# Folding the affine parts of two norms into the weights and biases behind them

## The chip, the cores and the metric

One core of a Trainium2 chip runs the whole program. The metric is device time in microseconds for one execution.

## What is computed

An audio tower over 8 batches of 750 tokens by 192 channels, all in fp32: a depthwise and a pointwise convolution with ReLU and max pooling to 375 tokens, a 2D Fourier transform and a norm; then an attention over tokens with residual; then a block with routed attention and a feed-forward part. Five norms occur. Cut to what matters here:

```python
h = h + _L0_attn_ref(_layernorm(h), ...)                  # second norm, no factor
h = h + _L0_ffn_ref(_layernorm(h), g1, b1, g2, b2, ...)

def _L0_ffn_ref(hidden_states, ...):
    normed = _ln(hidden_states, g1, b1)                   # third norm (with the plain one before it)
    scores = sigmoid(normed @ Wr + br)                    # 15% lowest scores are routed to attention
    q, kk, v = normed @ Wq + bq, normed @ Wk + bk, normed @ Wv + bv
    attn_out = softmax(q kk / sqrt(dh)) v @ Wo + bo
    pooled = sum(scores / (sum(scores) + 1e-6) * normed)
    mix_out = (normed + scores * pooled) @ Wm + bm
    h = hidden_states + where(routed, attn_out, mix_out)
    n2 = _ln(h, g2, b2)                                   # fifth norm
    return h + gelu(n2 @ W1 + bf1) @ W2 + bf2
```

`_ln(x, g, b)` is `(x - mean) * rsqrt(var + eps) * g + b`, with g and b of 192 channels.

## The kernel before

Tokens lie on partitions, as 3 tiles (`T`) of 125 (`P`); channels as 2 tiles (`CT`) of 96 (`C`); the 768 inner columns as 6 (`IT`) of 128. Each engine has its own program, a list of calls written out by hand in a function `step(p, q, r, w)`; a semaphore with a count for each batch links them. A step works on four batches at once: the front part of batch p (convolution to the first residual), the middle part (routed block) of the batch before it, q, the feed-forward part of the one before that, r, and the depthwise convolution of the batch that comes next, w. `pipeline` runs steps 0, 1 and 2, a loop over four more, and three closing steps. Engines take their calls in order, so a call that waits holds everything listed behind it on that engine.

The third norm (lines 517 to 542, VectorE) adds the attention's output to `res`, takes mean and variance, and lets GpSimd raise the variances to the power -0.5 (`power`, L799, for the two nested norms at once). While GpSimd works, L534 writes (res - mean) * g1 into `nr`; when the powers are there (`rs3`), `third_norm_end` with L541 writes nr * rs + b1. The subtraction L687 of the feed-forward input `n2T` stands between. TensorE's `routed_input` waits for `nr` (`nr_done`) and transposes it (L1046); keys, values, the scores and the routing follow from there. The fifth norm (659 to 682) does the same with L674 and L681 for `n2`, which TensorE's `forward_input` transposes behind `token_out` (L1138). `rows` holds eight vectors, each repeated on 125 partitions; g1, b1, g2 and b2 are four of them.

GpSimd runs, beside the powers, three adds in each step: L811 (`res` plus the attention's bias), L829 (`res_f`) and L834 (`res_q`). In step 0 it also splits the weights of the keys, values, mix and the feed-forward input into a high and a low part (`split_weight`, lines 785 to 790): one cast (L788) and one subtraction (L790) for each of `w_1`, `w_k`, `w_v` and `w_mp`, behind the add L811. `w_qkv32` is a view of `probsT`, and holds `w_qkv` first and `w_1` later.

The front part of step 0 has, in order, on TensorE: `qkv`, `token_logits` (L1119), `spread` (L1130), `token_out` (L1138). On VectorE: two pieces of the depthwise convolution of batch 1 (L369, L372), `token_norms`, two more taps, `token_max`, `token_softmax` (which ends with `pi_parts`, L485), `token_products` (L492 and the reduction L500, six times), `scaled_weights` (`natt`, L514), two more taps, `third_norm`. On ScalarE: `squares` (L878, L879), `token_exp`, `scaled_weights` (L890).

In the middle part TensorE's `pooled_row` multiplies the pooled token with Wm (L1191); ScalarE puts the result into a row of `w_m` and `w_mp` (L926, L928).

Of the kernel before, what the change touches and what calls it, by code (L numbers as in the profile page):

```python
# [6 lines left out]
P, T = 125, 3  # L7
# [27 lines left out]
def audio_tower(nc, dram, out):  # L35
# [3 lines left out]
    with ExitStack() as ctx:  # L39
# [13 lines left out]
        rows = sb("rows_sb", [P, 8, D])  # L53
# [79 lines left out]
        pl_row = sb("pl_row", [1, D])  # L133
# [43 lines left out]
        split = signal("split")  # L177
        dw_done = signal("dw_done", CT * (K))
# [17 lines left out]
        z_done, nrt_done, nr_done = signal("z_done", T), signal("nrt_done", T), signal("nr_done", T)  # L196
# [22 lines left out]
        n2t_done, n2_done = signal("n2t_done", T), signal("n2_done", T)  # L219
# [13 lines left out]
        def pieces(dst, name, cols=slice(None)):  # L233
# [12 lines left out]
                 + pieces(rows, "rows", slice(2, 8)))  # L246
        rests = [x for dst, name in (
            (w_out, "w_out"), (w_k32, "w_k"), (w_v32, "w_v"), (w_m, "w_m"), (w_2, "w_2"), (w_q, "w_q"), (w_o, "w_o"),
            (b_k, "b_k"), (q_mask, "q_mask"), (parity, "parity"), (pair, "pair"), (fold, "fold"), (later, "later"), (slot, "slot"), (b_1, "b_1"),
# [84 lines left out]
        def _(dve):  # L334
# [152 lines left out]

            def token_products(b, j0, j1):

                for j in range(j0, j1):  # L490
                    dve.wait_ge(*pib_ready.of(b, j + 1))
                    dve.tensor_tensor(u[:, j, :], w_s[:, j, :], xb[:, j % 2, 0:NE], ALU.mult).then_inc(u_done.sem, 1)  # L492
                    if j > 0:
                        dots_of(b, j - 1)
                if j1 == IT:
                    dots_of(b, IT - 1)
# [20 lines left out]
            def third_norm(b):  # L517
# [12 lines left out]
                dve.tensor_scalar(ve34[:, 1, :], var, 1 + EPS, EPS * EPS, ALU.mult, ALU.add).then_inc(ve3.sem, 1)  # L530
                if not first(b):
                    dve.wait_ge(*ns_ready.before(b))
                for t in range(T):
                    dve.scalar_tensor_tensor(out=nr[:, t, 0:D], in0=res[:, t, :], scalar=ln3[1][:, t, 0:1], in1=rows[:, 3, :],  # L534
                                             op0=ALU.subtract, op1=ALU.mult).then_inc(nrt_done.sem, 1)

            def third_norm_end(b):
                dve.wait_ge(*rs3.of(b))
# [54 lines left out]
            def pooled_tokens(b):  # L593
                dve.wait_ge(*pl_ready.of(b))
                dve.tensor_scalar(pl_s[:], zb[0:1, 1, D + 1:D + 2], 1e-6, None, ALU.add).then_inc(pl_steps.sem, 1)
                dve.wait_ge(*pl_steps.of(b, 1))
                dve.reciprocal(pl_r[:], pl_s[:]).then_inc(pl_steps.sem, 1)
                dve.wait_ge(*pl_steps.of(b, 2))
                if not first(b):
                    dve.wait_ge(*pl_turned.before(b))  # L600
                dve.tensor_scalar(pl_row[:], zb[0:1, 1, 0:D], pl_r[:], None, ALU.mult).then_inc(pl_steps.sem, 1)
# [57 lines left out]
            def fifth_norm(b):  # L659
# [10 lines left out]
                plus_eps(ln5, ve5)  # L670
                if not first(b):
# [5 lines left out]
            def fifth_norm_end(b):  # L677
                dve.wait_ge(*rs5.of(b))
# [18 lines left out]
            def step(p, q, r, w):  # L697
# [48 lines left out]
                if front:  # L746
                    token_softmax(p)
                    token_products(p, 0, 3)
# [27 lines left out]
        def _(pool):  # L776
# [24 lines left out]
            def step(p, q, r, w):  # L801
# [28 lines left out]
                if p is not None:  # L830
# [3 lines left out]
                    pool.tensor_tensor(res_q[:], res[:], rows[:, 7:8, :].to_broadcast([P, T, D]), ALU.add).then_inc(hz_done.sem, 1)  # L834
# [4 lines left out]
        def _(act):  # L839
# [45 lines left out]
            def scaled_weights(b):  # L885
# [5 lines left out]
                ins.then_inc(woa_act_done.sem, 1)  # L891

# [88 lines left out]
            def step(p, q, r, w):  # L981
# [46 lines left out]
                if front:  # L1028
                    token_exp(p)
                if middle:  # L1030
# [9 lines left out]
        def _(pe):  # L1040
# [80 lines left out]

            def spread(b, j):
# [195 lines left out]
            def step(p, q, r, w):  # L1318
# [50 lines left out]
                if front:  # L1369
                    token_logits(p)  # L1370
                if middle:
# [114 lines left out]
```

## Time and profile before

| | us |
|---|---|
| three timed runs | 647.49, 654.38, 654.84 (median 654.38) |
| the profiled execution | 647.86 |
| its span, from the first instruction to the last | 646.0 |

### The profile page before, as it was taken

What the parts mean: (1) busy time and instruction counts of PE and PEld (TensorE: products, weight loads), DVE (VectorE), ACT (ScalarE), POOL (GpSimd) and SP (SyncE); (2) the same over time, 40 slices, a digit from 0 to 9 for tenths busy, and PEclk for the clock granted to TensorE, in tenths of its full rate; (3) what the DMA queues carried; (4) which work ended last, traced back from release to release, by engine and by line L of the source; (5) the groups of instructions that cost most, each with busy time, mean ns of one, the idle gap of its engine ahead of it and who ended that gap; (6) DMA issues with size and microseconds to landing.
All of it is one profiled execution on the core that took longest, in us unless ns stands there. A gap on an engine that the chain in (4) does not pass through costs nothing.

```text
span 646.0 us, 9489 instructions
## 1 busy us (share of the span) xinstructions
PE 547.0 (85%) x3344; PEld 449.4 (70%) x3344; DVE 450.1 (70%) x1234; ACT 231.0 (36%) x614; POOL 94.4 (15%) x76
## 2 busy tenths in 40 slices
PE   1447398979999999999999999999989998787976
PEld 1326176758777878777877787788768777775765
DVE  5738868576878887789778887788778564824130
ACT  0014113440357035712581158125721564124311
POOL 5318010100210021002100301030103010200010
PEclk9987589576999999999999999999999999959689
DMA  8240010010000000010001000100000000000000
GB/s 209 75 124 1 0 36 2 1 36 1 1 1 24 15 19 1 2 36 18 0 0 36 18 0 0 36 18 0 0 0 19 2 0 1 19 0 2 1 18 18
DMA packets 8212, 12.73 MB, mean 20 GB/s; under 512 B 1891, under 2 KB 6717, under 8 KB 8184
## 3 DMA queue, kind: packets, MB, share of 16 engines
q1 hardware_dynamic: 8184, 12.37, 7.2%
q8 instruction: 16, 0.26, 0.2%
q14 instruction: 12, 0.10, 0.1%
HBM read 10.07 MB, written 2.30 MB: 19 GB/s over the span
## 4 chain that ended last, share of the span: by engine, by line
PE 58%; DVE 23%; ACT 11%; issue 6%; DMA 1%; POOL 1%; DVEq 0%; ACTq 0%; SPq 0%
PE xb L1138 8%; PE yb L1054 8%; PE zb L1054 7%; PE yb L1314 7%; PE xb L1084 5%; ACT probs L952 3%; PE xb L1093 3%; ACT w_sq L879 2%; DVE dw L390 2%; DVE nr L541 2%; PE zb L1284 2%; ACT w_s L878 2%; DVE st L343 2%; PE zb L1211 2%; ACT probsT L957 2%
## 5 line engine op out<-in xcount | busy, mean ns | idle before, releaser
L799 POOL TENSOR_TENSOR rs<-ve,half 125x3 f32<-125x3 f32 (+1 forms) x32 | 33.6, 1049 | 510.2 <-DVE ve L355 442.3
L372 DVE SCALAR_TENSOR_TENSOR dw<-x_in,w_dw_sb,dw 96x750 f32<-96x750 f32 x84 | 81.0, 1013 | 0.2
L1054 PE MATMUL yb<-n2T,w_sb 96*128 96x376 f32 x288 | 63.3, 366 | 5.5 <-DVE n2T L687 5.0
L1054 PE MATMUL xb<-xhT,w_qkv_sb 96*128 96x376 f32 x288 | 63.7, 367 | 4.8 <-DVE xhT L452 3.4
L1314 PE MATMUL yb<-w_sb,gelu 128*125 128x192 f32 x288 | 57.4, 344 | 6.3 <-ACT probs L952 5.7
L1054 PEld LDWEIGHTS xb<-xhT,w_qkv_sb 96*128 96x128 f32 x288 | 52.4, 205 | 11.3 <-DVE xhT L452 6.8
L1054 PEld LDWEIGHTS yb<-n2T,w_sb 96*128 96x128 f32 x288 | 52.8, 205 | 8.2 <-DVE n2T L687 5.5
L1314 PEld LDWEIGHTS yb<-w_sb,gelu 128*125 128x125 f32 x288 | 47.7, 193 | 12.7 <-ACT probs L952 7.1
L1138 PE MATMUL xb<-scratch,w_sq 128*125 128x192 f32 x288 | 52.7, 346 | 4.1 <-ACT scratch L890 4.1
L1138 PEld LDWEIGHTS xb<-scratch,w_sq 128*125 128x125 f32 x288 | 51.3, 202 | 4.9 <-DVE scratch L514 4.5
L957 ACT ACTIVATE probsT<-zb 125x384 f32<-125x384 f32 x48 | 26.5, 552 | 27.5 <-PE zb L1248 27.5
L1084 PE MATMUL xb<-dft_n_sb,pooled_h 125*96 125x376 f32 x96 | 33.6, 502 | 0.9 <-DVE pooled_h L401 0.9
L492 DVE TENSOR_TENSOR w_sq<-w_s,xb 128x376 f32<-128x376 f32 x48 | 25.2, 538 | 10.9 <-PE xb L1130 10.9
L979 ACT ACTIVATE gelu<-yb,b_sb 128x375 f32<-128x375 f32 x48 | 26.7, 571 | 14.8 <-PE yb L1054 13.4
L1248 PEld LDWEIGHTS zb<-ident_sb,probs 128*125 128x125 f32 x144 | 23.0, 206 | 12.9 <-issue 10.6
L1074 PE MATMUL xb<-w_pw_sb,dw 97*125 97x192 f32 x64 | 17.9, 364 | 15.1 <-DVE dw L390 14.6
L1130 PE MATMUL xb<-pi_parts,head_sel_sb 128*128 128x376 f32 x48 | 19.0, 452 | 13.7 <-DVE pi_parts L485 12.9
L890 ACT ACTIVATE scratch<-w_out_sb,natt 128x192 f32<-128x192 f32 x24 | 9.2, 445 | 58.3 <-DVE natt L512 58.3
L1248 PE MATMUL zb<-ident_sb,probs 128*125 128x128 f32 x144 | 28.2, 310 | 2.0 <-ACT probs L952 2.0
L973 ACT ACTIVATE n2T<-zb 96x750 fp32r<-96x750 f32 x8 | 6.3, 792 | 63.4 <-PE zb L1046 63.4
L878 ACT ACTIVATE w_s<-xb 128x375 f32<-128x375 f32 x48 | 25.5, 531 | 6.0 <-PE xb L1054 5.7
L1084 PEld LDWEIGHTS xb<-dft_n_sb,pooled_h 125*96 125x96 f32 x96 | 15.6, 170 | 15.8 <-issue 14.4
(186 smaller groups left out, 1142.8 us busy)
## 6 DMA issues: line engine op xcount, KB each, us to landing
x_in<-in_x SPq DMA_DIRECT2D x8, 567.0 KB, 4.3
out<-res_f SPq DMA_DIRECT2D x8, 281.2 KB
probsT<-in_w_qkv SPq DMA_DIRECT2D x1, 576.0 KB, 7.0
w_out_sb<-in_w_out SPq DMA_DIRECT2D x1, 576.0 KB
w_sb<-in_w SPq DMA_DIRECT2D x1, 576.0 KB
probsT<-in_w SPq DMA_DIRECT2D x1, 576.0 KB, 4.5
rows_sb<-in_rows SPq DMA_DIRECT2D x1, 504.0 KB
dft_n_sb<-in_dft_n SPq DMA_DIRECT2D x1, 493.5 KB
```

The source lines that it names most:

```text
L372: ins = dve.scalar_tensor_tensor(out=dw[0:C, c, :], in0=src, scalar=w_dw[:, c, k:k + 1], in1=dw[0:C, c, :], op0=ALU.mult, op1=ALU.add)
L492: dve.tensor_tensor(u[:, j, :], w_s[:, j, :], xb[:, j % 2, 0:NE], ALU.mult).then_inc(u_done.sem, 1)
L799: pool.tensor_tensor(out_[:], in_[:], half3[:] if len(in_.shape) == 3 else half3[:, 0, :], ALU.pow).then_inc(rs.sem, 1)
L878: act.activation(w_s[:, j, 0:N], xb[:, j % 2, 0:N], ACT.Copy)
L952: act.activation(probs[:, j, 0:N], score_bank(j)[:, 0:N], ACT.Exp, bias=nmax[:, j:j + 1], accum_out=psum_p[:, j:j + 1]).then_inc(prob_done ...
L957: act.activation(probsT[:, j, :, :], zb[0:P, 2 + j % 2, 0:T * 128].rearrange("p (t q) -> p t q", q=128), ACT.Copy).then_inc(prT_done.sem, 1)
L979: act.activation(gelu[:, j, 0:N], yb[:, j % 2, 0:N], ACT.Gelu, bias=b_1[:, j:j + 1]).then_inc(gelu_done.sem, 1)
L1054: ins = mm(o, a[:, k], b[:, l], start=start and k + l == 0, stop=stop and k == 1)
L1084: ins = mm(xb[0:C, c, 0:2 * KF], pooled_h[:, t, chan(c)], dft_n[:, t, :], start=(t == 0), stop=(t == T - 1))
L1138: ins = mm(o, u[:, j, tok(t)], w_oa[:, j, :], start=(j == 0), stop=(j == IT - 1))
L1248: ins = pe.transpose(zb[0:P, 2 + j % 2, 128 * t:128 * t + 128], probs[:, j, tok(t)], ident[:])
L1314: ins = mm(o, gelu[:, j, tok(t)], w_2[:, j, :], start=(j == 0), stop=(j == IT - 1))
```

## The change

`affine` holds g1, b1, g2, b2 by channel, on the 96 partitions of the weights' rows. In step 0, once: TensorE multiplies b1 with Wk, with Wv (and Wr), with Wq and with Wm, and b2 with W1 (`norm_shifts`, behind `token_logits`); VectorE adds these to the biases (`norm_shifts`, between `token_softmax` and `token_products`); ScalarE scales the rows of W1 by g2 and of Wk, Wv, Wm and Wq by g1, and keeps b1 Wm in `b_mix` (`norm_factors`, behind `token_exp`). GpSimd's four splits wait for these steps. The norms become one `tensor_scalar` pass each, (x - mean) * rs, in the `_end` functions. The pooled row takes b1 Wm times the sum of the pooling weights by one more product in each batch, for which `pl_row` gets two more columns. `result(r, 0)` is called between the two halves of the fifth norm.

```diff
-        rows = sb("rows_sb", [P, 8, D])
+        rows = sb("rows_sb", [P, 4, D])
+        affine = sb("affine_sb", [C, 4, CT])
+        b_mix = sb("b_mix", [1, D])
...
-                 + pieces(rows, "rows", slice(2, 8)))
+                 + pieces(rows, "rows", slice(2, 4)))
...
@@ VectorE
+            def norm_shifts():
+                dve.wait_ge(shift_ready.sem, 1)
+                dve.tensor_tensor(b_k[:], zb[0:C, 0, 0:CT], b_k[:], ALU.add)
+                dve.tensor_tensor(b_1[:], zb[:, 0, CT:CT + IT], b_1[:], ALU.add)
+                for k, w in ((1, w_v32), (2, w_q), (3, w_m)):
+                    ins = dve.tensor_tensor(w[C:C + 1, 0, :], zb[C:C + 1, k, 0:w.shape[2]], w[C:C + 1, 0, :], ALU.add)
+                ins.then_inc(bias_done.sem, 1)
...
-                if not first(b):
-                    dve.wait_ge(*ns_ready.before(b))
-                for t in range(T):
-                    dve.scalar_tensor_tensor(out=nr[:, t, 0:D], in0=res[:, t, :], scalar=ln3[1][:, t, 0:1], in1=rows[:, 3, :],
-                                             op0=ALU.subtract, op1=ALU.mult).then_inc(nrt_done.sem, 1)
 
             def third_norm_end(b):
                 dve.wait_ge(*rs3.of(b))
-                for t in range(T):
-                    dve.wait_ge(*nrt_done.of(b, t + 1))
-                    dve.scalar_tensor_tensor(out=nr[:, t, 0:D], in0=nr[:, t, 0:D], scalar=rs34[:, 1, t:t + 1], in1=rows[:, 4, :],
-                                             op0=ALU.mult, op1=ALU.add).then_inc(nr_done.sem, 1)
+                if not first(b):
+                    dve.wait_ge(*ns_ready.before(b))
+                for t in range(T):
+                    ins = dve.tensor_scalar(nr[:, t, 0:D], res[:, t, :], ln3[1][:, t, 0:1], rs34[:, 1, t:t + 1],
+                                            ALU.subtract, ALU.mult)
+                ins.then_inc(nr_done.sem, 1)
...
-                dve.tensor_scalar(pl_row[:], zb[0:1, 1, 0:D], pl_r[:], None, ALU.mult).then_inc(pl_steps.sem, 1)
+                dve.tensor_scalar(pl_row[:], zb[0:1, 1, 0:D + 2], pl_r[:], None, ALU.mult).then_inc(pl_steps.sem, 1)
...
-                for t in range(T):
-                    dve.scalar_tensor_tensor(out=n2[:, t, :], in0=h2[:, t, :], scalar=ln5[1][:, t, 0:1], in1=rows[:, 5, :],
-                                             op0=ALU.subtract, op1=ALU.mult).then_inc(n2t_done.sem, 1)
 
             def fifth_norm_end(b):
                 dve.wait_ge(*rs5.of(b))
-                for t in range(T):
-                    dve.wait_ge(*n2t_done.of(b, t + 1))
-                    dve.scalar_tensor_tensor(out=n2[:, t, :], in0=n2[:, t, :], scalar=ln5[3][:, t:t + 1], in1=rows[:, 6, :],
-                                             op0=ALU.mult, op1=ALU.add).then_inc(n2_done.sem, 1)
+                if not first(b):
+                    dve.wait_ge(*n2T_ready.before(b))
+                for t in range(T):
+                    ins = dve.tensor_scalar(n2[:, t, :], h2[:, t, :], ln5[1][:, t, 0:1], ln5[3][:, t:t + 1], ALU.subtract, ALU.mult)
+                ins.then_inc(n2_done.sem, 1)
...
                     token_softmax(p)
+                    if first(p):
+                        norm_shifts()
                     token_products(p, 0, 3)
...
                     fifth_norm(q)
+                if last:
+                    result(r, 0)
+                if middle:
                     fifth_norm_end(q)
                 if last:
-                    result(r, 0)
                     result(r, 1)
@@ GpSimd
                 if first(p):
-                    pool.wait_ge(rest_in.sem, REST)
-                    pool.wait_ge(w_1_in.sem, 16)
+                    pool.wait_ge(scaled_done.sem, 1)
                     split_weight(1, w_1, w_qkv32)
+                    pool.wait_ge(scaled_done.sem, 5)
+                    pool.wait_ge(bias_done.sem, 1)
                     split_weight(2, w_k, w_k32)
@@ ScalarE
+            def norm_factors():
+                act.wait_ge(shift_ready.sem, 1)
+                act.activation(b_mix[:], zb[0:1, 1, 0:D], ACT.Copy)
+                for w, n in ((w_qkv32, 2), (w_k32, 0), (w_v32[0:C], 0), (w_m[0:C], 0), (w_q[0:C], 0)):
+                    for c in range(CT):
+                        ins = act.activation(w[:, c, :], w[:, c, :], ACT.Copy, scale=affine[:, n, c:c + 1])
+                    ins.then_inc(scaled_done.sem, 1)
@@ TensorE
+            def norm_shifts():
+
+                pe.wait_ge(rest_in.sem, REST)
+                pe.wait_ge(w_1_in.sem, 16)
+                for k in range(CT):
+                    for c in range(CT):
+                        mm(zb[0:C, 0, k:k + 1], w_k32[:, c, chan(k)], affine[:, 1, c:c + 1], start=(c == 0), stop=(c == 1))
+                for j in range(IT):
+                    for c in range(CT):
+                        mm(zb[:, 0, CT + j:CT + j + 1], w_qkv32[:, c, 128 * j:128 * j + 128], affine[:, 3, c:c + 1],
+                           start=(c == 0), stop=(c == 1))
+                for k, w, p0 in ((1, w_v32, C), (2, w_q, C), (3, w_m, C), (1, w_m, 0)):
+                    for c in range(CT):
+                        ins = mm(zb[p0:p0 + 1, k, 0:w.shape[2]], affine[:, 1, c:c + 1], w[0:C, c, :], start=(c == 0), stop=(c == 1))
+                ins.then_inc(shift_ready.sem, 1)
...
-                    ins = mm(zb[0:1, 1, 64:64 + D], pl[:, c:c + 1], w_m[0:C, c, :], start=(c == 0), stop=(c == 1))
-                ins.then_inc(pwm_ready.sem, 1)
+                    mm(zb[0:1, 1, 64:64 + D], pl[:, c:c + 1], w_m[0:C, c, :], start=(c == 0), stop=False)
+                mm(zb[0:1, 1, 64:64 + D], pl_row[:, D + 1:D + 2], b_mix[:], start=False, stop=True).then_inc(pwm_ready.sem, 1)
...
                 if front:
                     token_logits(p)
+                if first(p):
+                    norm_shifts()
```

## Rows read from the trace of the kernel before

**Rows 1.** The page: busy time, share of the span and instructions of each engine.

```profile
PE 547.0 (85%) x3344; PEld 449.4 (70%) x3344; DVE 450.1 (70%) x1234; ACT 231.0 (36%) x614; POOL 94.4 (15%) x76
```

**Rows 2.** Groups by line, TensorE: count | busy us, mean ns | idle before, releaser.

```profile
L1046 PE MATMUL zb<-ident_sb,nr 125*96 125x125 f32 x48 | 7.4, 295 | 9.8 <-DVE nr L541 9.8
L1046 PE MATMUL zb<-ident_sb,n 125*96 125x125 f32 x48 | 6.5, 270 | 2.8 <-DVE n L681 2.8
```

**Rows 3.** Timeline around the third norm, in the loop: start, duration, engine, line, instruction.

```profile
295.97 1.42 POOL L799 TENSOR_TENSOR rs<-ve,half 125x6 f32<-125x6 f32 x1 [5.61 <-DVE ve L530]
296.79 0.93 DVE L687 TENSOR_TENSOR n2T<-zb,n2T 96x750 fp32r<-96x750 f32 x1
297.37 1.42 POOL L829 TENSOR_TENSOR res_f<-res_q,h 125x576 f32<-125x576 f32 x1
297.63 3.25 DVE L541 SCALAR_TENSOR_TENSOR nr<-nr,rs,rows_sb 125x192 f32<-125x192 f32 x3
298.93 1.41 POOL L834 TENSOR_TENSOR res_q<-res,rows_sb 125x576 f32<-125x576 f32 x1
...
300.94 0.84 PE L1046 MATMUL zb<-ident_sb,nr 125*96 125x125 f32 x6 [1.32 <-DVE nr L541]
```

**Rows 4.** Groups by line, VectorE, shapes apart.

```profile
L541 DVE SCALAR_TENSOR_TENSOR nr<-nr,rs,rows_sb 125x192 f32<-125x192 f32 x24 | 25.0, 1093 | 0.6 <-POOL rs L799 0.6
...
L674 DVE SCALAR_TENSOR_TENSOR n<-h,ag,rows_sb 125x192 f32<-125x192 f32 x24 | 8.6, 414 | 0.0
...
L445 DVE TENSOR_SCALAR even<-res,ag,rs 125x192 f32<-125x192 f32 x24 | 7.7, 376 | 3.6 <-POOL rs L799 3.6
```

**Rows 5.** Timeline, GpSimd's first and last split; depthwise passes in steps 0 and 1.

```profile
50.39 1.46 POOL L788 CAST w_sb<-probsT 96x1536 fp32r<-96x1536 f32 x1
...
61.45 1.56 POOL L790 TENSOR_TENSOR w_mp<-w_m_sb,w_mp 97x384 fp32r<-97x384 f32 x1
...
51.97 4.61 DVE L369 TENSOR_SCALAR dw<-x_in,w_dw_sb 96x750 f32<-96x750 f32 x2
56.51 5.65 DVE L372 SCALAR_TENSOR_TENSOR dw<-x_in,w_dw_sb,dw 96x750 f32<-96x750 f32 x4
...
96.69 1.24 DVE L369 TENSOR_SCALAR dw<-x_in,w_dw_sb 96x750 f32<-96x750 f32 x2
97.84 3.72 DVE L372 SCALAR_TENSOR_TENSOR dw<-x_in,w_dw_sb,dw 96x750 f32<-96x750 f32 x4
```

**Rows 6.** Chain that ended last: small products, at the lower and the full clock.

```profile
143.53 0.59 PE zb L1264 x4
...
253.54 0.74 PE zb L1191 x4
```

**Rows 7.** Timeline of step 0, ScalarE, TensorE and VectorE, in order of time.

```profile
61.93 0.20 ACT L879 ACTIVATION_READ_ACCUMULATOR w_sq<-xb 128x1 f32 x1
...
63.98 2.22 PE L1119 MATMUL xb<-w_sq,rhead 128*32 128x375 f32 x12 [2.83 <-DVE rhead L464]
...
70.45 0.61 DVE L485 SCALAR_TENSOR_TENSOR pi_parts<-pi_high,low_rows_sb,pi 128x376 fp32r<-128x376 f32 x1
71.90 1.00 DVE L492 TENSOR_TENSOR w_sq<-w_s,xb 128x376 f32<-128x376 f32 x2 [0.84 <-PE xb L1130]
...
79.63 8.73 PE L1138 MATMUL xb<-scratch,w_sq 128*125 128x192 f32 x36 [4.14 <-ACT scratch L890]
```

**Rows 8.** Stretches of step 0: length, busy time of five engines, PEclk, DMA.

```profile
66.50:71.00 4.50, 0.00 (x0) 0.00 (x0) 3.66 (x9) 0.66 (x2) 0.00 (x0) 0.50 0.00 0
...
84.00:86.00 2.00, 2.00 (x11) 2.00 (x10) 0.00 (x0) 0.00 (x0) 0.00 (x0) 0.75 0.80 239
```

**Rows 9.** The page's costliest groups: a ScalarE pass of 750 columns.

```profile
L973 ACT ACTIVATE n2T<-zb 96x750 fp32r<-96x750 f32 x8 | 6.3, 792 | 63.4 <-PE zb L1046 63.4
```

**Rows 10.** Timeline at the third norm of step 0, GpSimd and VectorE.

```profile
91.79 1.41 POOL L834 TENSOR_TENSOR res_q<-res,rows_sb 125x576 f32<-125x576 f32 x1
...
91.85 2.22 DVE L541 SCALAR_TENSOR_TENSOR nr<-nr,rs,rows_sb 125x192 f32<-125x192 f32 x3 [0.58 <-POOL rs L799]
```

More of the change, by code:

```diff
@@ L132, in audio_tower @@
         pl_r = sb("pl_r", [1, 1])
-        pl_row = sb("pl_row", [1, D])
+        pl_row = sb("pl_row", [1, D + 2])
         pl = sb("pl", [C, CT])
@@ L177, in audio_tower @@
         split = signal("split")
+        shift_ready, scaled_done, bias_done = signal("shift_ready"), signal("scaled_done"), signal("bias_done")
         dw_done = signal("dw_done", CT * (K))
@@ L195, in audio_tower @@
         bn3, ag3, ve3, rs3 = signal("bn3"), signal("ag3"), signal("ve3"), signal("rs3")
-        z_done, nrt_done, nr_done = signal("z_done", T), signal("nrt_done", T), signal("nr_done", T)
+        z_done, nr_done = signal("z_done", T), signal("nr_done")
         nT_ready, nT_high, nT_done = signal("nT_ready"), signal("nT_high"), signal("nT_done")
@@ L218, in audio_tower @@
         bn5, ag5, ve5, rs5 = signal("bn5"), signal("ag5"), signal("ve5"), signal("rs5")
-        n2t_done, n2_done = signal("n2t_done", T), signal("n2_done", T)
+        n2_done = signal("n2_done")
         n2T_ready, n2T_high, n2T_done = signal("n2T_ready"), signal("n2T_high"), signal("n2T_done")
@@ L245, in audio_tower @@
         heads = (pieces(head_mask, "head_mask") + pieces(temp, "temp") + pieces(head_sel32, "head_sel") + pieces(low_rows, "low_rows")
-                 + pieces(rows, "rows", slice(2, 8)))
+                 + pieces(rows, "rows", slice(2, 4)))
         rests = [x for dst, name in (
             (w_out, "w_out"), (w_k32, "w_k"), (w_v32, "w_v"), (w_m, "w_m"), (w_2, "w_2"), (w_q, "w_q"), (w_o, "w_o"),
-            (b_k, "b_k"), (q_mask, "q_mask"), (parity, "parity"), (pair, "pair"), (fold, "fold"), (later, "later"), (slot, "slot"), (b_1, "b_1"),
+            (b_k, "b_k"), (q_mask, "q_mask"), (parity, "parity"), (pair, "pair"), (fold, "fold"), (later, "later"), (slot, "slot"), (b_1, "b_1"), (affine, "affine"),
             (nsT[C:C + 1, 0, :], "ones_q"), (cxT[C:C + 1, 0, :], "ones_q2")) for x in pieces(dst, name)]
@@ L530, in third_norm, with third_norm_end @@
                 dve.tensor_scalar(ve34[:, 1, :], var, 1 + EPS, EPS * EPS, ALU.mult, ALU.add).then_inc(ve3.sem, 1)
+            def third_norm_end(b):
+                dve.wait_ge(*rs3.of(b))
                 if not first(b):
@@ L599, in pooled_tokens @@
                 if not first(b):
-                    dve.wait_ge(*pl_turned.before(b))
-                dve.tensor_scalar(pl_row[:], zb[0:1, 1, 0:D], pl_r[:], None, ALU.mult).then_inc(pl_steps.sem, 1)
+                    dve.wait_ge(*pwm_ready.before(b))
+                dve.tensor_scalar(pl_row[:], zb[0:1, 1, 0:D + 2], pl_r[:], None, ALU.mult).then_inc(pl_steps.sem, 1)
             def pooled_columns(b):
@@ L670, in fifth_norm, with fifth_norm_end @@
                 plus_eps(ln5, ve5)
+            def fifth_norm_end(b):
+                dve.wait_ge(*rs5.of(b))
                 if not first(b):
@@ L833, in step @@
                         pool.wait_ge(*h12_done.before(p))
-                    pool.tensor_tensor(res_q[:], res[:], rows[:, 7:8, :].to_broadcast([P, T, D]), ALU.add).then_inc(hz_done.sem, 1)
+                    pool.tensor_tensor(res_q[:], res[:], rows[:, 3:4, :].to_broadcast([P, T, D]), ALU.add).then_inc(hz_done.sem, 1)
             pipeline(pool, step)
@@ L1029, in step @@
                     token_exp(p)
+                if first(p):
+                    norm_factors()
                 if middle:
@@ L1370, in step @@
                     token_logits(p)
+                if first(p):
+                    norm_shifts()
                 if middle:
@@ L1447 @@
         "dft_d": np.stack([tiles(np.cos(turn_d), C), tiles(-np.sin(turn_d), C)], 1).astype(f),
-        "rows": np.broadcast_to(np.stack([a["L0_tok_gamma"], a["L0_tok_beta"], a["L0_attn_b_out"], a["L0_ffn_g1"], a["L0_ffn_b1"],
-                                          a["L0_ffn_g2"], a["L0_ffn_b2"], a["L0_ffn_bf2"]]), (P, 8, D)),
+        "rows": np.broadcast_to(np.stack([a["L0_tok_gamma"], a["L0_tok_beta"], a["L0_attn_b_out"], a["L0_ffn_bf2"]]), (P, 4, D)),
+        "affine": np.stack([a["L0_ffn_g1"], a["L0_ffn_b1"], a["L0_ffn_g2"], a["L0_ffn_b2"]]).reshape(4, CT, C).transpose(2, 0, 1),
         "ident": np.eye(128, dtype=f),
```

4 lines of the change are left out of this document (removed).

## The prediction

> **What bounds the kernel now.** I read the busy totals first: TensorE is busy 547.0 of 646.0 us and VectorE 450.1 [rows 1], so an instruction less on VectorE is worth something only where TensorE stands still for it. I therefore went to the groups of TensorE's instructions with the idle time in front of them. The transposes of the third norm's output waited 9.8 us for L541 over all eight batches, those of the fifth norm's output 2.8 us for L681 [rows 2]. These 12.6 us are all that faster norms can give where TensorE sets the pace. The timeline of one step of the loop shows why the first wait exists, and that of step 0 what the preparation of the weights runs beside.
>
> **The third norm.** L534 goes, and L541 becomes a `tensor_scalar`. L534's three passes end before `n2T`'s subtraction L687 starts at 296.79; without them L687 can start about 0.9 us earlier. But the last pass waits for GpSimd's power L799, which ends at 295.97 + 1.42 = 297.39 [rows 3], and that start depends on the variance alone, which the change leaves where it is. So removing L534 moves nothing behind it. What remains is the price of the last pass. L541 costs 1093 ns, while the same form in L674 costs 414 ns [rows 4]; its three take 3.25 us in the loop. Beside them GpSimd runs two adds, L829 from 297.37 to 298.79 and L834 from 298.93 to 300.34, and the three end at 300.88, right behind the second add [rows 3]. VectorE is held by GpSimd: one pass gets through in the gap between the adds, two wait for the second. Does a one-source `tensor_scalar` escape that? In step 0 the `tensor_scalar` L369 needs 4.61 us for two beside GpSimd's split of the weights and 1.24 us for two where GpSimd is idle [rows 5]. It is held like the two-source form. GpSimd's adds wait for nothing that the change moves, so the new passes end where the old ones did, less the difference of their own lengths: 0.038 us each by 414 against 376 ns [rows 4], and a little overlap, for the two that come after the second add. I take 0.15 us a step; 0 is the lower end. The upper end is the whole wait of 1.32 us a step (9.8 in all), if all three passes got in ahead of the first add. For eight steps: -1.2 us, between 0 and -9.8.
>
> The Trainium skill (SBUF — State Buffer, "SBUF: two separate sides") gives a reason: VectorE and GpSimd share a port pair under an exclusive lock, taken by whichever starts first, by `tensor_scalar` in a two-port mode as by an instruction with two SBUF inputs. Row and rule agree here, and the rule speaks against a gain from the shorter instruction alone.
>
> **The fifth norm.** L674 lies beside GpSimd's power in every step, so its removal gives nothing; L681's three become three of 376 ns. Behind them TensorE is still in `token_out`, and in all eight batches only 2.8 us were waited [rows 2], at the last batch and the first. I take -0.2 us in all; 0 to -1. That `result(r, 0)` now stands between costs nothing, since VectorE waits for the power there anyhow. `n2_done` and `nr_done` are now raised once, by the last pass; their readers waited for the last before.
>
> **One product more per step.** `pooled_row` on TensorE gains a product of 1 by 192 in fp32, which is two matmul instructions, as L1191's two products are four [rows 6]. Those four take 0.74 us at the full clock, so two take 0.37 us. TensorE works without a pause before and after, and what ScalarE and VectorE do next waits for TensorE's later transposes, so nothing hides it: 8 x 0.37 = +3.0 us. If part of it fits into small waits it is +1.5.
>
> **Step 0, the shifts.** TensorE now has `norm_shifts` behind `token_logits`: 4 + 12 products of one column and 8 of 192 or 193 columns, 24 in fp32, thus 48 instructions. L1264's four with 96-column weights take 0.59 us at the lower clock, 0.147 each [rows 6]. Eight such are 1.2 us; the 24 with 128-column weights, a third longer, 4.7 us; the 16 wide ones at twice L1191's 0.185, 5.9 us. That is 11.8 us at 1.2 GHz, 5.9 at 2.4. The granted clock is 0.50 (1.2 GHz) right behind `token_logits`; `token_out`, which starts at 79.63 at that level [rows 7], sees the higher one from the middle of 84 to 86, where the mean is 0.75 [rows 8], after 5.4 us of dense work. Taking the same here: 5.4 us do 46% of the work, the rest takes 3.2, in all 8.6 us. The ends are 5.9 and 11.8.
>
> When does it start? The squares of batch 0 end at 62.13 [rows 7]. In the kernel before VectorE was later than that: GpSimd's eight split instructions (50.39 to 63.01) lengthened six depthwise passes from 1.24 + 3.72 to 4.61 + 5.65 us, by 5.3 us, to 62.16 [rows 5], and a mask's product came behind. The splits now come later, so the depthwise passes end by 57 and the squares set the time, with three small operations behind them, which I put at 0.85 us: `token_logits` starts at 63.0 where it started at 63.98, so 1.0 us is won of the 5.3, and VectorE waits for ScalarE in the rest. It ends at 64.9 (2.22 us before [rows 7], a little less if more of it is at the higher clock); the shifts end at 64.9 + 8.6 = 73.5.
>
> VectorE has `pi_parts` ready at 71.06 - 1.0 = 70.1 [rows 7], then waits in `norm_shifts` until 73.5: the products of the tokens, the natural place of work, are queued behind that wait. TensorE's first `spread` is queued behind the shifts too. Five small adds at no more than the 0.33 us pace of a 192-column pass cost 1.2 us. The first product, at 71.90 before, starts at 74.7: +2.8 us. With the shifts at 5.9 or 11.8 us it is 0 or +6.0.
>
> **Step 0, the splits.** ScalarE copies a row and scales w_1 first (two passes of 768 columns, about 0.9 us each by L973's 0.792 for 750 [rows 9]), so GpSimd begins at about 73.5 + 2.1 = 75.6, and its eight instructions take 12.6 us as before [rows 5], to 88 or later. Now they lie beside the six reductions L500 and the scaling L514, which are two-source instructions and on the path to `token_out`, with no slack: what covered the same split before was the wait for the squares. ScalarE's other eight passes (3 us) end before `natt`, so they cost nothing. No row shows L500 beside GpSimd. Below: it is not held, 0. Above: VectorE must let GpSimd finish, 88.2 + 1.0 for L514 against 79.63 + 2.8 = 82.4 without a fight, +6.8, and near +8 with the alternation. I take the row of the same eight instructions, +5.3. `token_out` then starts at 79.63 + 2.8 + 5.3 = 87.7, +8.1.
>
> **The queues.** SP issues one small transfer more (0.4 us in front of w_1, which is needed 20 us after it lands) and loads fewer rows; both are off the path. `pl_row` has two columns more, 2 ns.
>
> **Sum.** Against the profiled execution's own 647.86 us (span 646.0): -1.2 - 0.2 + 3.0 + 8.1 = +9.7, 657.6 us. The three runs shown are 647.49, 654.38 and 654.84; with the profiled one, two stand at each of two levels some 7 us apart, and I cannot tell on which the next will stand. On the upper level the sum gives 664.1. I state 660.
>
> **Rivals.**
> Cold shifts and a full lock: TensorE stays at 1.2 GHz through the shifts (+6.0) and VectorE lets the whole split pass (+8). Place: step 0 between `token_logits` and `token_out`. 647.86 + 14.0 + 1.6 = 663.5, +2.4%, and 670 on the upper level. It decides from about +11.4 us in step 0. For it: products of one column may not bring the clock up. Against it: the depthwise passes got through the same split at half speed. The lock rule of the Trainium skill (SBUF — State Buffer, "SBUF: two separate sides"), taken at its word, by which the loser blocks for the whole instruction, would give this +8.
>
> Step 0 is cheap: the clock stays high because TensorE's pause before `token_logits` shrinks by 1.0 us, and L500 is not held. 647.86 + 0 + 1.6 = 649.5. Against it: L541, L372 and L369 are all held [rows 3, 5].
>
> The third norm's passes get in ahead of GpSimd's add, since VectorE now stands ready at the power's end, where before it came at 297.63, 0.26 us late. The wait of 9.8 us falls instead of 1.2: 657.6 - 8.6 = 649.0; with a cheap step 0 as well 640.9, 1.1% faster than before. Against it: in step 0 L541 came at 91.85, 0.06 us behind L834's start, and was held all the same [rows 10].
>
> **How the numbers follow.** The forecast has 0.47, cold shifts with the full lock 0.25, cheap step 0 0.16, the third norm ahead of GpSimd 0.12. The range over both levels is 648 to 669; the forecast's own is 653 to 666. A difference of 2% (13 us) is about what a measurement can tell from none. Over it lies most of the second case and the upper edge of the first: slower 0.27. Faster by 2% needs two cases together and a lucky level: 0.05. Within 2%: 0.68.
>
> **What would show it.** In the changed profile: the three new `nr` passes ending about 0.4 us after L834's end, with a mean near 1 us; 1.1 to 1.2 us of wait left before `nr`'s transposes; `pooled_row` six matmul instructions; `shift_ready` at about 73.5 with VectorE idle before its five adds; L500 well over 540 ns in batch 0; `token_out` of batch 0 starting near 88; the loop's step longer by 0.2 us. I am wrong if L500 of batch 0 stays at 540 ns, or the wait before `nr`'s transposes is gone.

## The result

| | us |
|---|---|
| kernel before, 20 runs | median 651.03 (644.58 to 654.84) |
| changed kernel, 20 runs | median 659.29 (652.12 to 668.34) |
| ratio, after to before | 1.0085, 95% interval 1.0053 to 1.0118 |
| profiled execution, before and after | 647.86 and 652.67 |
| its span, before and after | 646.0 and 650.9 |

The change makes the kernel about 0.9% slower: measurable, and within 2%. (The ratio leaves out disturbed executions, eight of the changed kernel at 665.26 us and more; the medians of all executions lie 1.3% apart.)

The busy line of the changed kernel's page answers to [rows 1]:

```profile
PE 552.8 (85%) x3408; PEld 451.2 (69%) x3408; DVE 434.1 (67%) x1191; ACT 235.8 (36%) x625; POOL 92.1 (14%) x76
```

VectorE has 16.0 us and 43 instructions less to do. TensorE has 5.8 us and 64 instructions more: 48 of the shifts and 16 of the extra product. The engine that sets the pace got the work.

Where the 4.9 us between the spans lie is read from the starts of the transposes of `nr` (L1046 before, L1065 after), the first call of each batch's middle part on TensorE. The columns are the start in batch 0, the time from there to batch 1, one step inside the loop, and the time from the last batch's transposes to the end of the span:

| | batch 0 | to batch 1 | one step of the loop | last batch to end |
|---|---|---|---|---|
| before | 94.13 | 73.79 | 66.56 | 78.83 |
| after | 102.84 | 70.21 | 66.57 | 78.61 |
| difference | +8.71 | -3.58 | +0.01 | -0.22 |

Step 0 loses 8.7 us, the loop gains nothing, and 3.6 us come back in step 1, where the same work ran at another clock. These rows give the granted clock (the third number from the end) of two stretches of step 1, 20 and 23 us long and counted from about the same place in the work; first the changed kernel:

```profile
118.00:138.00 20.00, 18.57 (x79) 13.69 (x79) 11.29 (x38) 7.02 (x23) 3.21 (x3) 0.57 0.00 1
138.00:161.00 23.00, 17.09 (x129) 13.28 (x124) 19.38 (x50) 9.05 (x29) 0.00 (x0) 0.93 0.09 26
```

then the kernel before:

```profile
110.00:130.00 20.00, 18.69 (x90) 14.84 (x90) 12.87 (x38) 9.23 (x29) 3.21 (x3) 0.66 0.00 1
130.00:153.00 23.00, 18.97 (x105) 13.84 (x103) 16.58 (x45) 6.84 (x22) 0.00 (x0) 0.63 0.09 25
```

0.93 against 0.63 in the second stretch goes with the gain, and the edit need not have made it. Four profiled executions further down (the kernel before with GpSimd's adds late) run the same code up to the end of the loop, and took 67.37 to 73.17 us from batch 0 to batch 1. Here are 23 us of step 1, starting about 38 us behind batch 0's transposes, of one with 72.41 us and of the one with 67.37:

```profile
130.00:153.00 23.00, 18.96 (x99) 13.71 (x98) 16.38 (x51) 4.94 (x16) 0.00 (x0) 0.59 0.10 27
134.00:157.00 23.00, 17.32 (x125) 13.91 (x126) 18.19 (x57) 4.28 (x13) 0.96 (x1) 0.93 0.09 26
```

Batch 0 came at 92.15 to 95.60 in the same four. So the first column is good to some 3.5 us and the second to some 6, and only differences beyond that can be put down to an edit by these columns alone.

**Step 0.** Timeline of the changed kernel (start, duration, engine, line, instruction):

```profile
63.89 1.45 PE L1138 MATMUL xb<-w_sq,rhead 128*32 128x375 f32 x12 [1.86 <-DVE rhead L467]
65.28 1.00 PE L1147 MATMUL zb<-affine_sb,kT 96*96 96x1 f32 x8
66.14 5.26 PE L1150 MATMUL zb<-affine_sb,probsT 96*128 96x1 f32 x24
...
70.37 0.61 DVE L488 SCALAR_TENSOR_TENSOR pi_parts<-pi_high,low_rows_sb,pi 128x376 fp32r<-128x376 f32 x1
71.33 1.45 PE L1154 MATMUL zb<-v,affine_sb 96*1 96x193 f32 x4
...
73.85 1.48 PE L1154 MATMUL zb<-w_m_sb,affine_sb 96*1 96x192 f32 x8
...
75.41 0.16 DVE L493 TENSOR_TENSOR b_k_sb<-zb,b_k_sb 96x2 f32<-96x2 f32 x1 [4.43 <-PE zb L1154]
...
76.60 1.00 DVE L503 TENSOR_TENSOR w_sq<-w_s,xb 128x376 f32<-128x376 f32 x2
...
77.44 1.46 POOL L796 CAST w_sb<-probsT 96x1536 fp32r<-96x1536 f32 x1 [26.40 <-ACT probsT L907]
77.52 1.78 DVE L511 CUSTOM_DVE_ANT_0 junk<-w_sq,w_s 128x375 f32<-128x375 f32 x1
...
78.98 3.61 POOL L798 TENSOR_TENSOR w_sb<-probsT,w_sb 96x1536 fp32r<-96x1536 f32 x1
...
79.69 3.30 DVE L511 CUSTOM_DVE_ANT_0 junk<-w_sq,w_s 128x375 f32<-128x375 f32 x1
...
88.15 1.21 DVE L525 TENSOR_TENSOR scratch<-w_out_sb,natt 128x576 f32<-128x576 f32 x1
...
89.50 7.86 PE L1173 MATMUL xb<-scratch,w_sq 128*125 128x192 f32 x36 [5.31 <-DVE scratch L525]
```

The stretches of the shifts in the same kernel:

```profile
66.00:71.40 5.40, 5.40 (x27) 5.38 (x28) 4.14 (x10) 0.66 (x2) 0.00 (x0) 0.50 0.00 0
71.40:75.40 4.00, 4.00 (x17) 1.50 (x17) 0.00 (x0) 0.00 (x0) 0.00 (x0) 0.50 0.00 0
```

Read the timeline downwards. TensorE goes through the shifts from 65.28 to 75.33, 10.05 us without a pause, and from 66 on at a granted clock of 0.50 (1.2 GHz). VectorE is ready at 70.98 (70.37 + 0.61) and waits 4.43 us. The first product starts at 76.60 (71.90 in [rows 7]). Then GpSimd's split (`w_sb` stands for `w_1` in the rows) and the reductions take turns. The first reduction starts 0.08 us behind the cast and takes 1.78 us; the second starts 0.71 us behind the subtraction, takes 3.30 us and ends 0.40 us behind it. Before, each of the six took 0.54 us. `token_out` starts at 89.50, 79.63 before.

**The third norm in the loop.** Timeline of the changed kernel, answering to [rows 3]:

```profile
301.55 1.32 POOL L807 TENSOR_TENSOR rs<-ve,half 125x6 f32<-125x6 f32 x1 [5.71 <-DVE ve L541]
...
302.84 1.41 POOL L838 TENSOR_TENSOR res_f<-res_q,h 125x576 f32<-125x576 f32 x1
...
302.91 3.13 DVE L548 TENSOR_SCALAR nr<-res,ag,rs 125x192 f32<-125x192 f32 x3 [0.60 <-POOL rs L807]
...
304.40 1.53 POOL L843 TENSOR_TENSOR res_q<-res,rows_sb 125x576 f32<-125x576 f32 x1
...
306.10 0.84 PE L1065 MATMUL zb<-ident_sb,nr 125*96 125x125 f32 x6 [0.90 <-DVE nr L548]
```

VectorE is idle for 0.60 us before the power's end, so the removed passes bring nothing earlier; the three new ones take 3.13 us where the old took 3.25. One line's instructions in this one step (shortest, median and longest duration in ns), first after, then before:

```profile
L548 DVE TENSOR_SCALAR nr<-res,ag,rs x3: 369/1459/1460, 302.9 to 304.6; 125x192 f32<-125x192 f32 x3
```

```profile
L541 DVE SCALAR_TENSOR_TENSOR nr<-nr,rs,rows_sb x3: 405/1373/1625, 297.6 to 300.5; 125x192 f32<-125x192 f32 x3
```

In both, two passes are held by an add and one is free. After, the free one is the second: it starts at 304.29, 0.11 us ahead of the second add, and only the last pass is held by that add. Before, the second pass and the second add both started at 298.93, and the add went first. So `nr` ends 0.11 us behind the second add (at 306.04) instead of 0.54, and the wait falls from 1.32 to 0.90.

TensorE's groups of the changed kernel (count, busy us, mean ns, idle before) answer to [rows 2]:

```profile
L1065 PE MATMUL zb<-ident_sb,nr 125*96 125x125 f32 x48 | 7.4, 295 | 8.5 <-DVE nr L548 8.5
...
L1065 PE MATMUL zb<-ident_sb,n 125*96 125x125 f32 x48 | 6.5, 270 | 2.6 <-DVE n L685 2.6
L1227 PE MATMUL zb<-b_mix,pl_row 1*1 1x192 f32 x16 | 4.2, 341 | 0.0
```

The extra product (L1227) has no wait in front, and in the loop the next instruction starts 0.41 us after it. That is as much as the third norm gained, 0.42.

### The profile page after: what moved, and what is told of

Read it like the earlier page. It is cut to its first block, busy times and chain, and to the rows that moved or that the text cites. A ratio compares the mean times of both kernels' runs of the same rounds, so it can differ in the third digit from the quotient of the medians.

```text
span 650.9 us, 9585 instructions
## 1 busy us (share of the span) xinstructions
PE 552.8 (85%) x3408; PEld 451.2 (69%) x3408; DVE 434.1 (67%) x1191; ACT 235.8 (36%) x625; POOL 92.1 (14%) x76
## 4 chain that ended last, share of the span: by engine, by line
PE 53%; DVE 21%; ACT 11%; issue 10%; POOL 3%; DMA 1%; DVEq 0%; ACTq 0%; SPq 0%; POOLq 0%
PE yb L1073 8%; PE zb L1073 6%; PE yb L1349 6%; PE xb L1103 5%; ACT probs L969 3%; PE xb L1173 3%; DVE junk L511 3%; PE xb L1112 3%; POOL rs L807 3%; ACT w_sq L888 2%; PE xb L1073 2%; DVE nr L548 2%; DVE dw L393 2%; DVE w_sq L503 2%; ACT w_s L887 2%
## 5 line engine op out<-in xcount | busy, mean ns | idle before, releaser
L807 POOL TENSOR_TENSOR rs<-ve,half 125x3 f32<-125x3 f32 (+1 forms) x32 | 32.0, 1000 | 491.1 <-DVE ve L358 440.7
L375 DVE SCALAR_TENSOR_TENSOR dw<-x_in,w_dw_sb,dw 96x750 f32<-96x750 f32 x84 | 79.1, 990 | 0.2
L1173 PE MATMUL xb<-scratch,w_sq 128*125 128x192 f32 x288 | 50.0, 334 | 6.5 <-DVE scratch L525 5.3
L1173 PEld LDWEIGHTS xb<-scratch,w_sq 128*125 128x125 f32 x288 | 48.7, 194 | 7.1 <-DVE scratch L525 7.1
L511 DVE CUSTOM_DVE_ANT_0 junk<-w_sq,w_s 128x375 f32<-128x375 f32 x48 | 30.4, 644 | 0.0
```

The source lines that it names most:

```text
L375: ins = dve.scalar_tensor_tensor(out=dw[0:C, c, :], in0=src, scalar=w_dw[:, c, k:k + 1], in1=dw[0:C, c, :], op0=ALU.mult, op1=ALU.add)
L511: dve.tensor_tensor_reduce(out=junk[:, j % 2, 0:N], in0=u[:, j, 0:N], in1=w_s[:, j, 0:N], scale=1.0, scalar=0.0, op0=ALU.mult, op1=ALU.add ...
L807: pool.tensor_tensor(out_[:], in_[:], half3[:] if len(in_.shape) == 3 else half3[:, 0, :], ALU.pow).then_inc(rs.sem, 1)
L1173: ins = mm(o, u[:, j, tok(t)], w_oa[:, j, :], start=(j == 0), stop=(j == IT - 1))
```

## The experiments

All stand beside the kernel before on the same chip. The times in the columns are those of the table above, read from one profiled execution of each kernel; the medians are of all executions.

| kernel | median us | ratio to before | batch 0 | to batch 1 | loop's step | to the end |
|---|---|---|---|---|---|---|
| after, adds late | 646.04 | 0.9925 [0.9891, 0.9958] | 101.85 | 69.52 | 65.29 | 87.62 |
| before, adds late | 639.37 | 0.9829 [0.975, 0.9908] | 95.60 | 73.17 | 64.83 | 83.70 |
| after, splits early | 661.02 | 1.0183 [1.0101, 1.0264] | 98.91 | 70.06 | 66.56 | 87.59 |
| after, preparation early | 657.59 | 1.0121 [1.004, 1.0203] | 95.06 | 73.73 | 66.54 | 87.66 |
| after, no extra product | 652.62 (one run) | | 102.95 | 72.71 | 66.13 | 78.49 |
| after, preparation early and adds late | 645.21 | 0.9936 [0.9899, 0.9974] | 95.14 | 69.54 | 65.29 | 89.21 |
| before, adds late, again | 638.89 | 0.9816 [0.9742, 0.989] | 92.15 | 72.41 | 64.86 | 84.13 |
| the same, 12 more products | 635.78 | 0.9783 [0.9746, 0.9821] | 93.18 | 70.23 | 64.83 | 81.25 |
| the same, 18 more products | 626.21 | 0.962 [0.9553, 0.9688] | 95.50 | 67.37 | 64.85 | 72.95 |

Inside the loop the steps of one kernel agree within 0.1 us, and the four kernels with the same loop (the kernel before with the adds late) give 64.83 to 64.86; the columns beside it move by several us with the clock. A mechanism of the loop is therefore judged by its step, not by the total.

**GpSimd's adds behind the norm.** One line, in the changed kernel and in the kernel before:

```diff
                     power(p, rs34, ve34, ve3, rs3)
+                    pool.wait_ge(*nr_done.of(p))
```

In the changed kernel:

> The changed kernel, with GpSimd's two adds (res_f and res_q) made to wait until the third norm's passes are done. If GpSimd holds VectorE at the third norm: the three new passes take 0.96 us together, as L448's do, instead of 3.13, TensorE's wait of 0.90 us before the transposes of nr is gone, a step of the loop falls from 66.57 to about 65.7, and the whole by about 7 us. If the passes are slow for a reason of their own (nr's rows of 194 columns, say): they keep 3 us, and the time does not move.

In the kernel before:

> The kernel before, with the same wait in front of GpSimd's two adds. If the port is the cause: L541's three passes take 1.07 us instead of 3.25 even with two SBUF inputs, the wait of 1.32 us before the transposes of nr is gone, a step falls from 66.56 to about 65.2, and the whole by 9 to 10 us: the two-pass norm then loses nothing to the one-pass norm. If the second pass itself is what costs: the step stays above 66 us.

Timeline of the kernel before with the adds late, and the three passes in the changed kernel with them:

```profile
296.56 1.06 DVE L541 SCALAR_TENSOR_TENSOR nr<-nr,rs,rows_sb 125x192 f32<-125x192 f32 x3
...
297.96 1.43 POOL L830 TENSOR_TENSOR res_f<-res_q,h 125x576 f32<-125x576 f32 x1 [1.64 <-DVE nr L541]
...
298.35 1.74 DVE L549 TENSOR_SCALAR zed<-res,ag,rs 125x192 f32<-125x192 f32 x3
298.39 0.81 PE L1047 MATMUL zb<-ident_sb,nr 125*96 125x125 f32 x6
```

```profile
365.02 0.96 DVE L548 TENSOR_SCALAR nr<-res,ag,rs 125x192 f32<-125x192 f32 x3 [0.60 <-POOL rs L807]
```

The three passes take 1.06 us instead of 3.25 (0.96 instead of 3.13 in the changed kernel), and TensorE waits for nothing. `zed` is held in their place (1.74 us), and nothing waits for it. The step falls by 1.73 us, more than the 1.32 that the wait showed. In the changed kernel it falls by 1.28 (its wait showed 0.90), more than the forecast 0.9. So the waits are GpSimd's adds, and with them away the fold gains nothing: its step is 0.46 us longer than that of the two-pass norms. That is about the extra product (0.44 by its removal, below), and the time of a norm's passes no longer counts.

**Splits early.** The splits go back to their old place, from weights that aren't scaled. Left out: the factors of W1, Wk, Wv and Wm, with them eight of ScalarE's ten scaling passes, and the shifts of the biases of Wv, Wq and Wm, which go to unused memory. GpSimd's part of the edit:

```diff
-                    pool.wait_ge(scaled_done.sem, 1)
+                    pool.wait_ge(rest_in.sem, REST)
+                    pool.wait_ge(w_1_in.sem, 16)
                     split_weight(1, w_1, w_qkv32)
-                    pool.wait_ge(scaled_done.sem, 5)
-                    pool.wait_ge(bias_done.sem, 1)
```

> The changed kernel with GpSimd's four splits at their old place, from weights that are not scaled (the factors of W1, Wk, Wv and Wm are left out, and the added rows of Wv and Wm go to unused memory; the output is not the reference's). The shifts on TensorE and VectorE's five adds stay where they are. If the splits beside the token products cost 5 us: the six reductions of batch 0 go back to 540 ns each, token_out of batch 0 starts near 84 instead of 89.5, the whole falls by about 5 us. If the products are late for the shifts alone: token_out stays near 89.

```profile
78.17 0.54 DVE L511 CUSTOM_DVE_ANT_0 junk<-w_sq,w_s 128x375 f32<-128x375 f32 x1
...
84.98 8.46 PE L1170 MATMUL xb<-scratch,w_sq 128*125 128x192 f32 x36 [4.14 <-ACT scratch L898]
```

All six reductions take 0.54 us, and `token_out` starts at 84.98 instead of 89.50. From the first product (77.25) it is 7.73 us, as before; in the changed kernel it is 12.90. The collision costs 5.17 us, and the shifts the rest. (ScalarE's passes are not the cause: in the changed kernel they end at 80.14, and two reductions behind that are held as well, 0.87 and 1.27 us.) The total didn't show the 5 us that were expected: the five timed executions lie anywhere from 648.03 to 662.10 us, and behind the loop the profiled one needed 9.0 us more than the changed kernel.

**Preparation early.** TensorE's shifts go ahead of the transposes of batch 0's front, VectorE's adds behind the second norm, ScalarE's scalings in between the squares; GpSimd follows at once. VectorE's new place, then TensorE's new and old one:

```diff
                     second_norm(p)
+                if first(p):
+                    norm_shifts()
...
+                if first(p):
+                    norm_shifts()
                 if front:
...
                 if front:
                     token_logits(p)
-                if first(p):
-                    norm_shifts()
```

> The changed kernel with the whole preparation earlier in step 0: TensorE's shifts in front of the transposes of xh (its idle time from 42 to 49), VectorE's adds behind the second norm, ScalarE's factors behind xhT's copies and between the squares, GpSimd's splits then from about 53 on. If the preparation's place is what costs: token_out of batch 0 starts at 79 to 81 as in the kernel before, and the whole falls by 5 to 9 us (less where step 1 runs at a lower clock again). If not its place but its work costs: token_out stays at 86 or later.

```profile
42.48 2.82 PE L1153 MATMUL zb<-affine_sb,probsT 96*128 96x1 f32 x24
...
52.98 8.40 DVE L375 SCALAR_TENSOR_TENSOR dw<-x_in,w_dw_sb,dw 96x750 f32<-96x750 f32 x4
...
72.37 0.97 PE L1168 MATMUL xb<-pi_parts,head_sel_sb 128*128 128x376 f32 x2 [5.56 <-DVE pi_parts L488]
...
80.78 8.79 PE L1176 MATMUL xb<-scratch,w_sq 128*125 128x192 f32 x36 [4.14 <-ACT scratch L899]
```

L1153's 24 instructions take 2.82 us here, at a granted clock of 1.00, instead of 5.26. The splits hold the depthwise passes now (8.40 us, 3.72 alone), beside the squares, as in the kernel before. `nr` of batch 0 comes at 95.06, 0.93 us later than before instead of 8.71: step 0's loss was in the main the place of the preparation, not its length. (The differences, 8.71 and 7.78 us, are larger than the 3.5 us by which the same code spreads there; 0.93 is not.) The total didn't fall by the expected 5 to 9 us: in the profiled execution 9.0 us more at the end and 3.5 us more in step 1 hide the gain, and the four timed ones, 656.26 to 658.15 us, don't show it either.

**No extra product.**

```diff
-                    mm(zb[0:1, 1, 64:64 + D], pl[:, c:c + 1], w_m[0:C, c, :], start=(c == 0), stop=False)
-                mm(zb[0:1, 1, 64:64 + D], pl_row[:, D + 1:D + 2], b_mix[:], start=False, stop=True).then_inc(pwm_ready.sem, 1)
+                    ins = mm(zb[0:1, 1, 64:64 + D], pl[:, c:c + 1], w_m[0:C, c, :], start=(c == 0), stop=(c == 1))
+                ins.then_inc(pwm_ready.sem, 1)
```

> The changed kernel without the extra product of each batch; the part b1 Wm of the pooled row is left out, and nothing else. If the fold's cost in the loop is that product, which lies open on TensorE, the step between the starts of the third norm's transposes falls from 66.57 to 66.16 us (0.41 us, by L1227's own duration), with the three new passes of the third norm as late as in the changed kernel. If the product lies in a wait that is there anyhow, the step stays at 66.5 to 66.6. The transposes of the third norm in step 0 start at 102.8 by both.

```profile
307.85 0.84 PE L1065 MATMUL zb<-ident_sb,nr 125*96 125x125 f32 x6 [0.89 <-DVE nr L548]
...
373.98 0.31 PE L1065 MATMUL zb<-ident_sb,nr 125*96 125x125 f32 x1 [0.89 <-DVE nr L548]
```

The step between these two starts is 66.13 us, 0.44 less: the product lies open. (The last row is cut short by the window.) The one total, 652.62 us, is that of the changed kernel's profiled execution (652.67) all the same, since step 1 took 72.71 us here against 70.21.

**Both remedies on the changed kernel.**

> The changed kernel with the preparation moved ahead of the squares of batch 0 and GpSimd's two adds behind the third norm's passes. If step 0's cost is the place of the preparation, and the loop's wait is GpSimd's adds, the two effects add up: third norm's transposes of step 0 at about 95 us, the loop's step at 65.3, no wait in front of those transposes; against the kernel before that is +1 in step 0 and -1.25 in each of the six steps of the loop, 640 to 643 us where the drain steps run as in the kernel before, and up to 9 us more where TensorE's clock falls there for longer. If the fold were worth something by itself, it would end under the kernel before with the adds late (639.4); if the preparation costs something wherever it stands, it ends over 646.0, the changed kernel with the adds late.

The effects add up (95.14 and 65.29). The whole lies over the expected 640 to 643 us, and the drain is the longest of all (89.21). It ends 5.8 us over the kernel before with the adds late, so the fold gives nothing back even then. But it ends only 0.8 us under the changed kernel with the adds late alone, and its ratio is no better, though `nr` of batch 0 comes 6.7 us earlier. Where the rest of step 0's gain went in the timed executions, these runs don't show.

**The end of the kernel.** Behind the loop the kernels so far took 78.5 to 89.2 us. The closing steps behind the loop, the drain, have long waits on TensorE (3.17, 3.29 and 1.92 us in the first of them, with the adds late), and its clock stands at 0.50 there for 16 us and more. Products whose result nobody reads were put on TensorE where it waits, on the kernel before with the adds late:

```diff
+                if middle and not front:
+                    pe.wait_ge(*h1_done.of(q))
+                    fill(7)
                 if last:
                     forward_up(r, 0)
                 if middle:
                     routed_input(q)
+                if middle and not front:
+                    fill(5)
```

> The kernel before with GpSimd's two adds behind the third norm, and twelve products more on TensorE in the first of the drain steps, where it waits, whose result nobody reads. If the granted clock of 0.50 in the drain comes from those waits, the drain (from the last transposes of the third norm to the end) takes 71 to 76 us instead of 78.8 to 87.7, with a clock near 0.9 in its first 40 us, and the whole about 632 to 636 us. If the clock falls for another reason, the products only lengthen TensorE's work: 639 to 645 us, with the same stretches at 0.50.

The second version has four more ahead of `ranks(q)` and two ahead of the first `turn`; the kernel without them ran on the same chip:

> The kernel before with GpSimd's two adds behind the third norm, once more, to stand on the same chip beside the one with more products in the drain: 638 to 644 us, with the loop's step at 64.83.

> As the kernel with twelve products more in the first drain step, with six more behind them: four ahead of the ranks (where TensorE waited 1.9 us for VectorE at 562.6) and two ahead of the first turn (1.4 us at 583.5). If the clock fell at about 567 because of those waits, it stays at 0.9 or over until the next long wait, and the drain takes 71 to 76 us instead of 81.3: 626 to 631 us in all. If the first twelve products helped by the time they were in place alone, or the clock falls for another reason, the stretch behind 567 keeps its 0.50, and the time stays at 634 to 638.

Stretches of 16 us of the drain, with twelve and with eighteen more from the last transposes of `nr` on, without them from 4 us behind these. Without more products:

```profile
557.10:573.10 16.00, 13.84 (x63) 11.50 (x64) 4.48 (x17) 5.54 (x12) 0.00 (x0) 0.72 0.00 1
573.10:589.10 16.00, 14.10 (x57) 10.51 (x57) 3.01 (x8) 5.97 (x15) 0.00 (x0) 0.50 0.00 1
589.10:605.10 16.00, 15.21 (x101) 12.27 (x101) 2.64 (x7) 5.30 (x15) 0.00 (x0) 0.71 0.00 1
```

with twelve more:

```profile
551.90:567.90 16.00, 12.52 (x75) 10.30 (x74) 8.44 (x20) 6.34 (x13) 2.87 (x2) 0.96 0.00 1
567.90:583.90 16.00, 15.21 (x60) 11.16 (x58) 1.83 (x6) 4.76 (x11) 0.00 (x0) 0.50 0.00 1
```

with eighteen more:

```profile
551.00:567.00 16.00, 14.40 (x86) 11.48 (x86) 8.86 (x21) 6.25 (x13) 3.06 (x2) 1.00 0.00 1
567.00:583.00 16.00, 13.69 (x87) 9.96 (x87) 5.01 (x13) 10.39 (x29) 0.00 (x0) 0.97 0.00 1
583.00:599.00 16.00, 14.20 (x106) 11.95 (x104) 4.26 (x17) 0.85 (x2) 0.96 (x1) 0.92 0.00 1
```

With twelve the clock holds until the next waits, and the drain, 81.25 us, is 2.9 us shorter; with eighteen it holds through them, and the drain takes 72.95 us instead of 84.13. So the low granted clock there comes from TensorE's waits, and filling them settles it. The drain's forecast of 71 to 76 us came true with eighteen, not with twelve. This kernel, without the fold, is the fastest of all: 626.21 us, 3.8% under the kernel before.

## Why the prediction was right, and where it was not

The time (659.29 against 660), the sign and a difference within 2% were as forecast, and so was the mechanism: TensorE is the bound, the norm's passes wait for GpSimd, and step 0 pays for the preparation. The sum of +9.7 us against the profiled execution was twice the +4.8 that came. The stated 660 lay between the sums on two levels, 657.6 and 664.1, since the forecast could not choose; that the median fell 0.7 us beside it is luck. The medians lie 8.3 us apart; by the ratio, 0.85% of 651 us, the change costs 5.5 us.

**Third norm: -0.15 us a step forecast, -0.42 measured.** The step that failed is "the new passes end where the old ones did, less the difference of their own lengths". Two passes got in before the second add's work where one did before, won by the 0.11 us shown above. The forecast that they would still be held, and end right behind the second add (0.11 us; 0.4 forecast), was right. Right, too, was that all three passes would not get ahead of the adds by themselves; that took the adds' wait. The total of 8.5 us of wait against 9.8 looks like the forecast -1.2, but by accident: in the last batch the wait grew from 0.92 to 2.44, because the products in front of it ran faster (1.29 us against 2.25) and started 0.9 us behind the variance instead of 1.9, now that L534 does not stand ahead of `n2T`'s subtraction.

**Fifth norm:** the wait fell by 0.2, as forecast.

**Extra product: 0.37 us a step forecast,** 0.41 by its row and 0.44 by its removal. With the third norm's -0.42 the loop's step is unchanged, +0.01 against +0.2.

**Shifts: +2.8 us forecast for the first product, +4.7 measured.** The mis-sized term is the duration: 8.6 us forecast, 10.05 measured. The step that failed is the clock: the forecast let it rise after 5.4 us of dense work, as it did in `token_out`, but it stood at 0.50 through 9.4 us of products without a pause. In this the rival with the cold shifts was right; its 11.8 us were too long by the 16 wide instructions, 5.9 us forecast and 4.0 measured (71.33 to 75.33), while the 24 instructions of L1150 took 5.26 against 4.7. The early preparation shows the other level: the same 24 in 2.82 us. Of the 1.0 us to be won at `token_logits` 0.1 came (63.89 against 63.98), since the squares ended 0.88 us later (63.01 against 62.13); 0.6 of that was there before they began. The five adds took 1.2 us, as forecast.

**Splits: +5.3 us forecast, +5.17 measured,** confirmed by the splits at their old place (7.73 us against 12.90). They ran from 77.44 to 88.75; 75.6 to 88 was forecast. The rival with VectorE behind the whole split (+8) fell. Why less: the reductions took 1.78, 3.30, 0.53, 0.87, 0.54 and 1.27 us, so behind the long first weight the reductions were held for 1.1 us more, not for the whole of it. The Trainium skill (SBUF — State Buffer, "SBUF: two separate sides") says that whichever starts first keeps the shared ports for its whole instruction. The trace agrees: the reduction that started 0.71 us behind the subtraction took 3.30 us. What I drew from it in that rival, +8 us, did not come: two reductions started 0.06 and 0.05 us ahead of a subtraction and took 0.53 and 0.54 us.

**Step 0 in all: `token_out` at 87.7 forecast, 89.50 measured.** `token_out` itself ran 0.87 us shorter (7.86 against 8.73) and the wait before the transposes was 0.29 shorter, so 8.71 of the 9.87 us were left at `nr`.

**Not foreseen: -3.6 us in step 1,** the clock. No term of the sum stood for it, and it is the largest part of the gap between +9.7 and +4.9. It lies within the spread of the same code (67.37 to 73.17 us), so nothing shows it to be a gain of the fold.

## What to carry to other kernels

A shorter instruction gains little where another engine holds it: ask first what holds it, and move that. One wait on GpSimd, which put two adds with slack behind VectorE's urgent passes, gave 1.73 us a step and 1.7% of the whole; taking half the passes away gave 0.42 us a step, and the product that it needs took them back. Work "once, at the start" has to be put where the start has slack: up to batch 0's transposes the same preparation cost 8.7 us in one place and 0.9 in another, though no total here shows that difference. And where TensorE's clock is low behind long waits, filling them can be worth more than the edit under study, 2.0% here.

## What the runs showed of the hardware that was not expected

- A wait that the trace shows on TensorE as 1.32 us cost 1.73 us of the step, one of 0.90 cost 1.28. From start to start, the products of `n2T` in front of the transposes take 2.63 us with the wait and 1.15 without it, which is 1.48 and not 1.32; the transposes themselves 0.79 against 0.65, and the products behind them 3.58 against 3.50. That is 1.70 of the 1.73. So the loss is read from starts; why the instructions behind a wait take longer stays open.
- Whether VectorE's second pass or GpSimd's second add went first was decided by 0.11 us in the step shown, and as far as the waits tell the same way in every step of the loop (1.32 to 1.33 us before, 0.90 after, in steps of 66.56 to 66.59 and of 66.57 us).
- The drain, the same instructions, took 78.61 us in the changed kernel and 87.59 with only its splits moved; that is why the total of one execution could not rank these kernels. Why step 1 ran at 0.93 in one execution and at about 0.6 in another, with the same code too, was not tried and stays open.
